# Two attentions' tables in one kernel: the first's loaded behind x, the second's output weights prepared in the first's lead-in, x in five pieces, and one wait at a later copy

**Profile.** How to read it: one execution, slowest core, us unless ns; L and a number is a source line. 1 busy time by engine, 2 the same in 40 slices (tenths; PEclk the granted TensorE clock), 3 DMA queues, 4 the chain that set the end, 5 groups by cost and what they waited for, 6 DMA issues and landing times. The chain is left out here.

```text
span 2172.1 us, 82958 instructions
## 1 busy us (share of the span) xinstructions
PE 2031.3 (94%) x28380; PEld 1567.1 (72%) x28380; DVE 1903.7 (88%) x4323; ACT 1573.5 (72%) x3516; POOL 1571.2 (72%) x1456
## 2 busy tenths in 40 slices
PE   3899999976999999999999799999999967999999
PEld 2788888863666666666665689999999944666666
DVE  5799999987888888988988789999999968888888
ACT  3788888876555655556555578888888756888887
POOL 1577676743666666666666799999999933888887
PEclk9899999988999999999999899999999977999999
DMA  5100000002422223222220355555555520000000
GB/s 166 28 6 6 6 6 7 6 3 64 111 85 86 78 82 87 82 79 89 79 77 29 63 81 90 83 90 83 90 83 90 83 59 1 15 10 14 10 14 15
DMA packets 476443, 121.41 MB, mean 56 GB/s; under 512 B 431879, under 2 KB 446855, under 8 KB 475604
## 3 DMA queue, kind: packets, MB, share of 16 engines
q1 hardware_dynamic: 476084, 120.41, 25.1%
q10 hardware_dynamic: 288, 0.07, 0.0%
HBM read 106.51 MB, written 13.89 MB: 55 GB/s over the span
## 5 line engine op out<-in xcount | busy, mean ns | idle before, releaser
L1242 POOL TENSOR_TENSOR f_low<-f_hidden,f_high 128x512 f16<-128x512 f32 x336 | 442.2, 1321 | 217.3 <-ACT f_high L1174 215.4
L1200 DVE TENSOR_TENSOR f_hidden<-f_hidden,f_share 128x512 f32<-128x512 f32 x336 | 374.2, 1114 | 0.0
L1389 POOL TENSOR_TENSOR f_low<-f_hidden,f_high 128x512 f16<-128x512 f32 x256 | 296.4, 1159 | 74.3 <-ACT f_high L1332 74.3
L1180 ACT ACTIVATE f_act_out<-f_gate 128x512 f32<-128x512 f32 x336 | 200.3, 596 | 192.8 <-PE f_gate L1144 192.8
L1223 DVE SCALAR_TENSOR_TENSOR f_hidden<-f_up,f_act_out 128x512 f32<-128x512 f32 x336 | 229.6, 683 | 82.6 <-PE f_up L1144 50.7
L1174 ACT ACTIVATE f_high<-f_hidden 128x512 f16<-128x512 f32 x336 | 210.5, 627 | 72.8 <-DVE f_hidden L1200 71.6
L1154 PE MATMUL f_y<-w_high,f_high 128*128 128x128 f16 x1344 | 242.4, 219 | 2.2 <-POOL f_low L1242 2.2
L1790 POOL TENSOR_TENSOR a_q_head_high<-a_q_t_high,a_head_mask 128x2048 f16<-128x2048 f16 x64 | 233.0, 3640 | 14.9 <-DVE a_value L1877 7.4
L1154 PE MATMUL f_y<-w_low,f_high 128*128 128x128 f16 x1344 | 242.4, 219 | 0.0
L1154 PE MATMUL f_y<-w_high,f_low 128*128 128x128 f16 x1344 | 242.4, 219 | 0.0
L1790 POOL TENSOR_TENSOR a_q_head_low<-a_q_t_low,a_head_mask 128x2048 f16<-128x2048 f16 x64 | 233.1, 3642 | 0.0
(11 more groups left out here) (279 smaller groups left out, 8165.8 us busy)
## 6 DMA issues: line engine op xcount, KB each, us to landing
f_share<-expert_shares SPq DMA_DIRECT2D x128, 256.0 KB, 3.2
a_q_pos<-queries SPq DMA_DIRECT2D x64, 512.0 KB
f_share<-expert_shares SPq DMA_DIRECT2D x128, 128.0 KB, 3.0
relative_values<-a_rel_all SPq DMA_DIRECT2D x512, 8.0 KB
x_all<-in_x SPq DMA_DIRECT2D x4, 1024.0 KB, 8.0
f_share<-expert_shares SPq DMA_DIRECT2D x128, 32.0 KB, 1.8
queries<-a_q_parts SPq DMA_DIRECT2D x64, 64.0 KB, 3.2
a_rel<-relative_values SPq DMA_DIRECT2D x64, 64.0 KB, 2.1
```

The costliest lines, as they stand in the source:

```text
L1180: nc.scalar.activation(act_out[m % RING][:, :], gate_ps[m % BANKS][:, :], ACT.Silu, scale=1.0 / WSCALE).then_inc(act_ready, 1)
L1200: nc.vector.tensor_tensor(hidden[r][:, :], hidden[r][:, :], share[k][:, :, :].rearrange("p t q -> p (t q)"), ALU.mult).then_inc(scaled, 1)
L1242: nc.gpsimd.tensor_tensor(low[r][:, :], hidden[r][:, :], high[r][:, :], ALU.subtract).then_inc(low_ready, 1)
L1389: nc.gpsimd.tensor_tensor(low[k][:, :], hidden[k][:, :], high[k][:, :], ALU.subtract).then_inc(low_ready, 1)
```

**Starting point.**

- median of three runs: 2180.55 us (2179.08 to 2180.61)
- the profiled execution: 2174.02 us, span 2172.1 us
- mean granted TensorE clock: 0.972
- PE busy: 2031.3 us, 94% of the span
- DVE, ACT, POOL busy: 1903.7, 1573.5, 1571.2 us
- transferred: 121.41 MB

**Reference program.**

```
x = x + tanh(g_xattn[0]) * attention0(ctx, ctx, layernorm(x))     # 16 heads, exp features of q, k and v
x = x + tanh(g_ffn[0])   * experts0(layernorm(x))                 # 8 experts, router and actor
x = x + tanh(g_xattn[1]) * attention1(layernorm(x), ctx, ctx)     # 16 heads, relative tables
x = x + tanh(g_ffn[1])   * experts1(layernorm(x))                 # 8 experts, 2 of them per row
```

**Change tried.** Four things. (1) x comes in five pieces of 4, 12, 16, 16 and 16 batches. (2) A class `FeatureTables` holds the first attention's seven tables and four of the second attention's (`w_o`, `b_v`, `b_o`, `b_rows`); SP issues these eleven loads right behind x, in the load block, and `AttentionTables.loads` shrinks from eight to four. In `a0` DVE waits for `features.loaded`, and ACT's wait for `weights_ready` stands at the first exponential. (3) The preparation of the second attention's output moves into DVE's program of `a0`, behind the five products and before the first maximum, with the bias product on PE at the end of slot -1; in `a1` the instructions and the waits on them are gone, and the high part of `w_out` is made by DVE. (4) The wait for `r_in` moves from the first copy of a batch to its fourth.

```diff
-    G = 4
+    EDGES = (0, B // 16, B // 4, B // 2, 3 * B // 4, B)
+    PIECES = [(a, b) for a, b in zip(EDGES, EDGES[1:])]
...
-                for g in range(G):
-                    own = slice(g * B // G, (g + 1) * B // G)
-                    sp.dma_start(x_all[:, own, :], x[:, own, :]).then_inc(loaded[g], 16)
+                for g, (a, b) in enumerate(PIECES):
+                    sp.dma_start(x_all[:, a:b, :], x[:, a:b, :]).then_inc(loaded[g], 16)
+                for t, src in features.loads:
+                    sp.dma_start(t, src).then_inc(features.loaded, 16)
...
-                for t, src in WEIGHTS:
-                    sp.dma_start(t[:, :], src).then_inc(weights_in, 16)
-                sp.dma_start(fc_w[:, :, :], io["fc_w"]).then_inc(weights_in, 16)
...
+                    if isinstance(n, int) and n == -1:
+                        pe.wait_ge(attention.prepared, 2)
+                        nc.tensor.matmul(fin_ps[:, 0:D], features.b_v[:, :], features.w_o[:, :], start=True,
+                                         stop=True).then_inc(bias_ready, 1)
...
                 def features(n, p):
                     if inside(n, 0, B):
                         act.wait_ge(z_ready, n + 1)
+                        if isinstance(n, int) and n == 0:
+                            act.wait_ge(weights_ready, 6)
...
-                act.wait_ge(weights_ready, 6)
                 slots(act, -3, LO, HI, LAST, slot)
...
-                dve.wait_ge(weights_in, 16 * (len(WEIGHTS) + 1))
+                dve.wait_ge(features.loaded, 16 * len(features.loads))
...
+                nc.vector.tensor_scalar(w_o[:, :], w_o[:, :], gates[:, 2:3], None, ALU.mult).then_inc(prepared, 1)
+                nc.vector.tensor_scalar(b_o[:, :], b_o[:, :], gates[:, 2:3], None, ALU.mult).then_inc(prepared, 1)
+                nc.vector.tensor_copy(bias_rows[:, :], b_rows[:, :]).then_inc(prepared, 1)
+                dve.wait_ge(prepared, 3)
+                nc.vector.tensor_copy(w_out[0][:, :], w_o[:, :]).then_inc(prepared, 1)
...
+                dve.wait_ge(bias_ready, 1)
+                nc.vector.tensor_tensor(b_o[:, :], b_o[:, :], fin_ps[:, 0:D], ALU.add).then_inc(prepared, 1)
+                dve.wait_ge(prepared, 10)
+                nc.vector.tensor_copy(out_rows[:, :], b_o[:, :]).then_inc(prepared, 1)
...
-                    if isinstance(n, int) and n == -2:
-                        output_bias()
...
-                    if isinstance(n, int) and n == -2:
-                        high_output()
...
-                    if isinstance(n, int) and n == -1:
-                        output_tables()
...
                         if u == 0:
                             wait(act, r_out[p], (n - p) * QC * 8)
+                        if u == 3:
                             wait(act, r_in[p], (n - p) * 8)
-                        if u == 3:
                             wait(act, mixed_ready, n - 1)
```

More of the change, by code:

```diff
@@ L125, in _, with load_x @@
                                                    op0=ALU.mult, op1=ALU.mult).then_inc(step, 1)
-def load_x(nc, B, x, x_all, stats, routers, attention):
-    G = 4
+def load_x(nc, B, x, x_all, stats, routers, attention, features):
+    EDGES = (0, B // 16, B // 4, B // 2, 3 * B // 4, B)
+    PIECES = [(a, b) for a, b in zip(EDGES, EDGES[1:])]
     with ExitStack() as ctx:
-        loaded = [ctx.enter_context(nc.semaphore(f"x_loaded{g}")) for g in range(G)]
+        loaded = [ctx.enter_context(nc.semaphore(f"x_loaded{g}")) for g in range(len(PIECES))]
         cleared, filled = (ctx.enter_context(nc.semaphore(n)) for n in ("routers_cleared", "routers_filled"))
@@ L159, in _, with feature_attention @@
                     nc.vector.memset(gelu.half[own, :], 1.0)
-                for g in range(G):
+                for g, (a, b) in enumerate(PIECES):
                     dve.wait_ge(loaded[g], 16)
-                    for n in range(g * B // G, (g + 1) * B // G):
+                    for n in range(a, b):
                         nc.vector.bn_stats(stats[:, n, :], x_all[:, n, :])
-def feature_attention(nc, B, io, x_all, stats, mean, rstd, xn_shift, ident, gates, ctx_t, weights, attention):
+def feature_attention(nc, B, io, x_all, stats, mean, rstd, xn_shift, ident, gates, ctx_t, weights, attention, features):
     with ExitStack() as ctx:
@@ L215, in feature_attention @@
         prep_ps, fin_ps = ps("prep"), ps("fin")
-        weights_in, ctx_in = sem("weights_in"), [sem(f"ctx_in{p}") for p in range(2)]
+        ctx_in, bias_ready = [sem(f"ctx_in{p}") for p in range(2)], sem("bias_ready")
         weights_ready, ctx_high, ctx_split = sem("weights_ready"), sem("ctx_high"), sem("ctx_split")
@@ new lines, in _ @@
+                nc.vector.tensor_scalar(b_rows[:, :], b_rows[:, :], ident[:, 1:2], None, ALU.mult).then_inc(prepared, 1)
+                dve.wait_ge(prepared, 7)
+                nc.vector.scalar_tensor_tensor(out=bias_rows[:, :], in0=bias_rows[:, :], scalar=ident[:, 0:1],
+                                               in1=b_rows[:, :], op0=ALU.mult, op1=ALU.add).then_inc(prepared, 1)
+                nc.vector.tensor_tensor(attention.sel[:, :], ident[:, 0:1].broadcast_to([P, P]),
+                                        ident[:, 1:2].broadcast_to([P, P]), ALU.add).then_inc(prepared, 1)
@@ L512, in row_max @@
+                dve.wait_ge(prepared, 13)
+                nc.vector.scalar_tensor_tensor(out=out_rows[:, :], in0=out_rows[:, :], scalar=ident[:, 0:1],
+                                               in1=b_o[:, :], op0=ALU.mult, op1=ALU.add).then_inc(prepared, 1)
                 def row_max(n, u):
@@ L1667, in slot @@
                     scores(n + 1, o, 0)
[L1669 to L1673, removed]
                 slots(pe, FIRST, LO, HI, LAST, slot)
@@ L2006, in flamingo_kernel @@
             s_dram = nc.dram_tensor("expert_shares", [NE, B * P], F32).ap()
[L2007 to L2010 removed]
+            with ExitStack() as early:
+                features = FeatureTables(nc, early, io)
+                load_x(nc, B, io["x"], x_all, stats, routers, attention, features)
+                layernorm_constants(nc, "ln0", stats, mean[:, :, 0], rstd[:, :, 0], B, xn_shift[:, :, 0])
+                feature_attention(nc, B, io, x_all, stats, mean, rstd, xn_shift, ident, gates, ctx_t,
+                                  (*w0, w0_cuts), attention, features)
             layernorm_constants(nc, "ln1", stats, mean[:, :, 0], rstd[:, :, 0], B)
```

101 lines of the change are left out of this document (37 added, 64 removed).

**After the run.** New time over old: 0.9952, so close to no change.

The changed kernel takes 2169.22 us (median of five runs, 2166.23 to 2171.42), the kernel before beside it 2179.08 us: a ratio of 0.9952, 95% interval 0.9939 to 0.9965, that is 9.9 us less. The profiled execution takes 2167.30 us, with a span of 2165.3 us, against 2174.02 and 2172.1.

The account below looks back on a forecast made before the run. PE fills both attention loops, so gains lie in the load block, lead-ins and loop filling: 0.6 + 5.6 + 3.1 + 0.3 = 9.6 us, giving 2164.4 profiled and 2171.0 as median, range 2168.5 to 2173.5.

Parts of the forecast that it names:

- part 4: Second attention's loop filling: the moved wait gains 0.3 us (bounds 0 and 5.0), as PE then meets SP's queue; full loop nothing.
- rival C: First attention: stage cuts are paced by their transfers, PE waits until 61.17, parts 1 and 2 give nothing; 2177, chance 0.08.
- Part 1: Load block: x in five pieces lets DVE's statistics start and end earlier; gain 0.6 us (bounds 0 and 0.78).
- the cover that the text called thin: Load block: SP's last issue at about 19.4 us, ahead of DVE's 20.2; one microsecond more on SP loses the gain.
- Part 2: First attention's lead-in: tables loaded behind x let ACT start with the block; gain 5.6 us (bounds 3.7 and 6.0).
- The lock: First attention's lead-in: DVE and POOL block each other on their shared port pair; 0.3 us lost at the maximum (0 to 0.7).
- Part 3: Second attention's lead-in: without the output weights' preparation POOL's third mask comes 3.1 us earlier (bounds 1.2 and 3.1).
- the held cast: Second attention's lead-in: a 3.35 us DVE cast beside POOL's mask delays `a_k_t_low`; removing it saves the third mask's 1.9 us wait.
- rival A: Second loop's filling: the moved wait frees it and PE gains its 5.0 idle us; 2166, chance 0.12.
- the prediction's exchange of waits: Second loop's filling: with ACT's wait gone, PE almost at once waits on SP's queue for the queries' gather; 0.3 us gained.
- B: Both lead-ins gain only partly, 3.7 and 1.2 us, through late context, POOL's lock and the queries' way; 2175, chance 0.14.
- D: Second attention's loop: bunched copies make SP fall behind, 0.25 us a turn costs 13.8 us; 2185, slower, chance 0.04.

Follow-up runs that it names:

- order: The changed kernel with the first attention's eleven tables issued behind the routers' loads; ratio 0.9949 to the kernel before.
- order_four: The changed kernel with the eleven tables behind the routers' loads and x in four equal pieces; layernorm starts at 21.23 us, no whole-time ratio given.
- after2: The changed kernel measured once more, unaltered; ratio 0.9951 to the kernel before.
- prepback: The changed kernel with the preparation of the second attention's output back in the second attention; ratio 0.9963 to the kernel before.
- u0: The changed kernel with the wait for the values read back at the first copy of a batch again; ratio 0.998 to the kernel before.
- waitonly: The kernel before with the moved wait alone; ratio 0.9984 to the kernel before.
- the pair of the fastest kernels: The changed kernel with stage cuts in three lots and tables behind the routers' loads, wait moved or at the first copy; ratios 0.9889 and 0.9902.
- u0_again: The changed kernel with the wait at the first copy of a batch, measured a second time; ratio 0.9972 to the kernel before.
- best_u0: The changed kernel with stage cuts in three lots, tables behind the routers' loads and the wait at the first copy; ratio 0.9902 to the kernel before.
- four: The changed kernel with x in four equal pieces again; ratio 0.995 to the kernel before.
- after: The changed kernel in its first measurement; 2169.22 us, ratio 0.9952 to the kernel before.

**Why the prediction came out as it did.**

**The bottleneck and its end.** That PE fills both loops by its busy time (with a reservation in part 4) and that the lead-ins decide was right. The stall for the context moved as a whole (36.61 to 30.85 us after the block's start), which rules out rival C.

**Part 1: wrong in sign.** The step that failed is the count of SP's issues: 0.43 to 0.5 us each, last issue at 19.4. It took 21.9, because two issues were held 1.74 and 1.51 us behind x, and the load block lasted 1.2 us longer (1.5 to 2.0 us in the later profiles) instead of 0.6 shorter. The piece itself did what was worked out (DVE's start at 6.15 to 6.8, and about 0.5 us of the 0.78 on DVE), as order and order_four show; the cover that the text called thin was not there. The price of an issue came from the old block, where small loads stood behind x and none was held.

**Part 2: 5.6 us forecast, 5.8 at the stall's end in the first profile, about 4.6 for the stage on average.** The first attention took 444.30 and 443.95 us in the two kernels with the old lead-in, and 438.26 to 440.70, 439.5 on average, in the nine with the new one and the cuts in one lot. The starts were as forecast. No run puts the tables alone back, so this term rests on the profiles. (5.97 - 0.3 makes 5.67, which the text wrote as 5.6.) Two terms were off by tenths. The exponential waited for PE (0.47 us) and not for its table load, because it needs all four passes of the group, 1.71 us, where the text counted two; so it moved 5.67 and not 5.97 us. The lock cost 0.1 to 0.2 us at the maximum (6.52 us after the block's start, 6.60 in after2, 6.43 in prepback), not 0.3. The rest lies in the cuts: from the first one to the next context SP took 57.18 - 36.91 = 20.27 us before, 52.49 - 32.66 = 19.83 in the first profile after, and 53.80 - 33.05 = 20.75 in after2, so the end of the stall carries the spread of 20 us of transfers.

On the lock: two DVE operations of the moved chain took 0.67 and 0.60 us beside `a_kfeat`, where 0.28 and 0.29 are usual, and POOL's pair took 1.48 us with them and 1.36 without (prepback). The Trainium skill ("SBUF — State Buffer", section "Who interferes with whom") has it that the second comer blocks, whichever engine it is; the trace agrees with both directions now, but the bill is small, as PE's scores come last.

**Part 3: right at the third mask.** 3.14 us there against 3.1, in every profile with the preparation moved; prepback gives it back. That the whole time gains as much is less firm: 2.6 us, with intervals that overlap. The two reasons given (the held cast, the bias product) are not told apart by these runs.

**Part 4: the step that failed in size.** 0.3 us forecast; four comparisons say 5.5 (u0 twice, taken together), 3.5 (waitonly), and 2.8 or 1.2 (the pair of the fastest kernels, by ratios or by medians). Something near 3 to 5 us fits them, and the upper bound of 5.0 us and rival A, with a chance of 0.12, were nearer than the forecast. But the place that rival A gave for it isn't borne out either. In the filling the prediction's exchange of waits held: in 48 us of it PE waits 3.7 to 6.8 us for ACT's copy and the gather in the four profiles with the wait at the first copy (before, u0, u0_again, best_u0), 5.0 on average, and 3.8 to 6.9, 4.8 on average and nearly all of it for the gather, in the eight with the new lead-in and the wait moved. So these waits give 0.2 us, about what was forecast; the rest of the gain was put at nothing, and where it lies the runs don't show.

For the loop the reason was that "in the full loop PE has no gap", and that rested on a busy time of 443.93 of 444 us. From the last output product of batch 8 to that of batch 56 the same matmuls, to one record, were busy 399.81 us before and 398.62 after (columns as in the earlier trace rows; the kernel before, then the one after):

```profile
1317.27:1717.15 399.88, 399.81 (x9556) 384.94 (x9553) 376.01 (x1057) 339.16 (x962) 387.36 (x193) 1.00 0.55 87
```

```profile
1311.33:1709.95 398.62, 398.62 (x9555) 384.28 (x9553) 373.65 (x1057) 343.20 (x962) 387.60 (x193) 1.00 0.56 87
```

The clock is 1.00 in both, so a PE that was "full" before still had 1.2 us to give. That the moved wait took them isn't shown: the seven other profiles with it moved behind the new lead-in have 402.75 to 404.2 us for the same stretch. The Trainium skill ("Perfetto Trace Analysis", section "Tensor Engine Instruction (MATMUL, LD_WEIGHTS)") warns that a matmul's end in a trace is a model and not a measurement; these rows agree, as a busy time with a share of 1.00 came out 1.2 us shorter for the same matmuls.

Where the moved wait's gain lies stays open. The loop's two waits are plain (ACT's list in the loop, u0, then four, the same 48 turns):

```profile
ACT a_rel_all L1761 <- DMA a_rel<-relative_values: 40.9, 48, 1.7
```

```profile
ACT a_rel_all L1761 <- PE a_rel L1633: 32.2, 107, 0.8
```

But from the third mask to batch 4 the filling took 71.9 to 74.8 us in the three profiles of changed kernels with the wait at the first copy and 69.7 to 73.6 in the eight with it moved, the last seven batches 56.1 to 57.6 and 55.5 to 56.4, the 48 turns 403.1 to 404.2 and 398.6 to 404.2. Each points the same way, by about 1 us on average, and in each one execution differs from the next by more than that. The kernel before and waitonly, which differ by the wait alone, point the other way in all three: 71.8, 56.2 and 399.9 us with the wait at the first copy, 73.6, 58.0 and 403.8 with it moved, although waitonly is the faster of the two by the timed runs.

**Sum.** +1.2 to 2.0, -4.6 to -5.8, -3.1 and -3 to -5 us make 9 to 13 us less; 9.9 and 11.7 were measured in the two comparisons. The forecast of 9.6 held by luck in two of its four terms: the load block's loss and the moved wait's gain, both outside what was forecast for them, had opposite signs. With the wait undone 0.0024 x 2184 = 5.2 us are left, about what the other three make (+1.5, -4.6 and prepback's -2.6).

**The other rivals.** B did not come: part 2 and part 3 gave nearly their whole terms. D did not come: a turn of the loop takes 8.30 to 8.42 us on average with the wait moved and 8.33 to 8.42 without.

**What to carry to other kernels.**

Before loads are moved to a block "where they are hidden", count that queue's issues against the block's end, and don't price an issue behind a large transfer by its median: here the thirteenth and fourteenth took 1.5 to 2 us each. A stall on a small transfer behind 20 us of large ones is worth looking at first: three lots instead of one gave 13 us, more than the whole change. Where a term rests on a busy share of 1.00, keep a range for it; and size an edit of a few us by repeated timed pairs, since a single profile of this kernel moves by more than that.

**What the runs showed of the hardware that was not expected.**

**An issue can be held.** On SP's queue two issues took 1.2 to 2.1 us each instead of 0.43 once x and seven tables stood ahead of them, whichever loads they were (after, four, prepback). With the routers' small loads between x and the tables it was mainly one, of 1.26 to 1.68 us, some 10 us behind x (order, order_four and the two fastest kernels). What holds them wasn't measured.

**The same code ran 3.2 us longer or shorter with the granted clock.** The router stage behind the first attention, untouched by the change, took 41.0 to 41.7 us in some profiles and 43.0 to 44.4 in others. Its stretch in the first profile after the change, and in after2, the same kernel:

```profile
467.30:511.60 44.30, 34.53 (x160) 21.62 (x160) 34.90 (x97) 32.42 (x58) 14.30 (x16) 0.69 0.00 1
```

```profile
468.70:509.80 41.10, 28.11 (x160) 18.10 (x160) 34.79 (x97) 32.29 (x58) 14.65 (x16) 0.87 0.00 1
```

The same 160 matmuls are busy 34.53 us at a mean granted clock of 0.69 and 28.11 at 0.87. The kernel before has 41.09 us in its one profile, and 44.35 in waitonly, which has the same code up to there. So the +2.93 us of the first table is a matter of the execution; without it the profiles differ by 9.7 us, as the timed runs do.
